# TensorE's expert program as a six-trip loop in an attention and mixture-of-experts kernel

**Trace summary.** How to read it: one execution, slowest core, us unless ns; L and a number is a source line. 1 busy time by engine, 2 the same in 40 slices (tenths; PEclk the granted TensorE clock), 3 DMA queues, 4 the chain that set the end, 5 groups by cost and what they waited for, 6 DMA issues and landing times. The chain is left out here.

```text
span 3366.5 us, 66014 instructions
## 1 busy us (share of the span) xinstructions
PE 3076.9 (91%) x23334; PEld 2090.1 (62%) x23334; DVE 2665.4 (79%) x4622; ACT 2268.3 (67%) x5009; POOL 872.8 (26%) x930
## 2 busy tenths in 40 slices
PE   6884999999999999999999646999999999999998
PEld 4452343344343434434334225999999999999998
DVE  5436888988888898888888288888888888888886
ACT  2330777777877777777787626776667666766674
POOL 0002111111111111111111101444554455445544
PEclk9995999999999999999999875999999999999999
DMA  7771111111111111011110051656655665566562
GB/s 262 211 238 54 48 52 52 52 37 31 38 52 52 52 49 32 30 47 52 52 52 2 32 206 63 228 215 230 229 214 217 230 230 212 218 225 233 213 215 89
DMA packets 113534, 424.59 MB, mean 126 GB/s; under 512 B 29814, under 2 KB 31872, under 8 KB 82496
## 3 DMA queue, kind: packets, MB, share of 16 engines
q1 hardware_dynamic: 87648, 367.14, 30.7%
q0 software_dynamic: 24992, 52.29, 4.9%
q10 hardware_dynamic: 576, 1.05, 0.1%
HBM read 337.20 MB, written 85.79 MB: 126 GB/s over the span
## 5 line engine op out<-in xcount | busy, mean ns | idle before, releaser
L601 ACT ACTIVATE probs<-scores 128x512 f32<-128x512 f32 (+3 forms) x2560 | 1227.0, 532 | 417.8 <-PE scores L746 368.3
L617 DVE TENSOR_REDUCE maxima<-fill 128x2 f32<-128x1024 f32 x768 | 908.7, 1221 | 104.9 <-PE fill L699 98.9
L746 PE MATMUL scores<-Q,K 50*128 50x512 f32 (+3 forms) x2560 | 595.4, 461 | 73.9 <-ACT probs L601 52.7
L1410 PE MATMUL gu<-x_hi,w_hi 128*128 128x256 f32 x2272 | 643.9, 283 | 1.4 <-DVE x_lo L1342 1.4
L1410 PE MATMUL gu<-x_lo,w_hi 128*128 128x256 f32 x2272 | 643.8, 283 | 0.0
L1410 PE MATMUL gu<-x_hi,w_lo 128*128 128x256 f32 x2272 | 643.7, 283 | 0.0
L746 PEld LDWEIGHTS scores<-Q,K 50*128 50x128 f32 x2560 | 242.8, 185 | 643.2 <-ACT probs L601 606.7
L762 PE MATMUL acc<-probs,V 128*32 128x512 f32 (+3 forms) x5120 | 601.8, 549 | 0.9 <-POOL probs L562 0.9
L1337 DVE TENSOR_TENSOR w_lo<-X,w_hi 128x512 fp32r<-128x512 f32 x852 | 566.3, 685 | 15.3 <-ACT w_hi L1295 1.3
L1295 ACT CAST w_hi<-X 128x512 fp32r<-128x512 f32 x852 | 506.6, 622 | 5.7 <-PEq L874 5.7
L1312 ACT ACTIVATE X<-gu 128x256 f32<-128x256 f32 x568 | 218.2, 384 | 394.9 <-PE gu L1410 394.9
(11 more groups left out here) (198 smaller groups left out, 3850.9 us busy)
## 6 DMA issues: line engine op xcount, KB each, us to landing
X<-wi_gate_in SPq DMA_DIRECT2D x71, 1024.0 KB, 5.2
X<-wi_up_in SPq DMA_DIRECT2D x71, 1024.0 KB, 8.5
X<-wo_in SPq DMA_DIRECT2D x71, 1024.0 KB, 10.8
qparts<-parts SPq DMA_DIRECT2D x128, 128.0 KB, 2.2
kparts<-parts SPq DMA_DIRECT2D x128, 128.0 KB, 2.3
vstore<-vst SPq DMA_DIRECT2D x16, 1024.0 KB, 4.3
Q<-qparts SPq DMA_DIRECT2D x128, 128.0 KB
K<-kparts SPq DMA_DIRECT2D x128, 128.0 KB
```

What stands on the lines that cost most here:

```text
L601: nc.scalar.activation(probs[:, s % NP, h, c0:CH], scores[:, bank(s * QH + h, par, SB, NS * QH), c0:CH], ACT.Exp, scale=SCALE).then_inc(pr ...
L617: last = nc.vector.tensor_reduce(maxima[:, g, :, hp, t4, part], both, AXX, ALU.max)
L746: last = mm(scores[:, bank(n + a, par, SB, NS * QH), c0:CH], K[r0:r0 + KROWS, par, kt // 4, hp, kt % 4 * P:(kt % 4 + 1) * P], Q[r0:r0 + KR ...
L1410: last = mm(gu[:, f % GU_BUFS, a], w[sw][:, n % 2, a, k, f * P:(f + 1) * P], x[sx][:, k], start=(a == 0 and j == 0), stop=(j == len(todo) ...
```

**Timings so far.**

| what | value |
|---|---|
| median of 3 runs | 3371.88 us (3370.82 to 3380.31) |
| profiled execution | 3368.24 us, span 3366.5 us |
| PE busy | 3076.9 us, 91% of the span |
| DVE, ACT, POOL busy | 2665.4, 2268.3, 872.8 us |
| first expert matmul to the end of the span | 2094.81 to 3366.5 us |

**Reference program.**

```python
# x_flat: 8192 tokens x 256; E = 8 experts, F = 1024, capacity 1280, TOP_K = 2
for k in range(TOP_K):
    disp = zeros((E, capacity, D)).at[eid, pos_c].add(where(valid, x_flat, 0.0))
    gate = silu(einsum('ecd,efd->ecf', disp, wi_gate))
    up = einsum('ecd,efd->ecf', disp, wi_up)
    expert_out = einsum('ecf,edf->ecd', gate * up, wo)
    out = out + where(valid, ew * expert_out[eid, pos_c], 0.0)
```

**Change tried.** Unit 0 is written out, then a hardware loop of 6 trips runs units 1 to 60, ten to a trip, and units 61 to 70 are written out. Inside the loop the unit's number is a register expression, `trip * BODY + i`, and so is every semaphore count that is waited for; buffer halves are picked by the constant `i`, whose parity is the unit's. The matmuls, their operands and their order stay the same, and only TensorE's program is touched.

```diff
+    LOOPS, BODY = 6, 10
...
-                def turn(n):
-                    pe.wait_ge(x_in[n % 2], (n // 2 + 1) * 16 * UT)
+                def turn(n, i=0):
+                    pe.wait_ge(x_in[i % 2], ((n - i % 2) * 8 + 16) * UT)
                     at_least(pe, x_lo_done, n)
...
-                            last = nc.tensor.transpose(xp[:, k, t * P:(t + 1) * P], xg[:, n % 2, t, k * P:(k + 1) * P], ident[:])
+                            last = nc.tensor.transpose(xp[:, k, t * P:(t + 1) * P], xg[:, i % 2, t, k * P:(k + 1) * P], ident[:])
...
-                def unit(n):
+                def unit(n, i, more=True):
...
-                                last = mm(gu[:, f % GU_BUFS, a], w[sw][:, n % 2, a, k, f * P:(f + 1) * P], x[sx][:, k],
+                                last = mm(gu[:, f % GU_BUFS, a], w[sw][:, i % 2, a, k, f * P:(f + 1) * P], x[sx][:, k],
...
-                    if n + 1 < UNITS:
-                        turn(n + 1)
+                    if more:
+                        turn(n + 1, i + 1)
...
-                            last = mm(yp[:, t, 0:D], h[sh][:, f, t * P:(t + 1) * P], wd[sw][:, n % 2, f],
+                            last = mm(yp[:, t, 0:D], h[sh][:, f, t * P:(t + 1) * P], wd[sw][:, i % 2, f],
...
-                for n in range(UNITS):
-                    unit(n)
+                unit(0, 0)
+                with pe.Fori(0, LOOPS) as trip:
+                    for i in range(1, BODY + 1):
+                        unit(trip * BODY + i, i)
+                for n in range(LOOPS * BODY + 1, UNITS):
+                    unit(n, n, n + 1 < UNITS)
```

**Estimate beforehand.** The prediction took TensorE alone to bound the expert stage. To 3372 us it added 0 for register work and five jumps of 1.5 us, 7.5 us, giving 3379 us, with a range of 3369 to 3396 us.

**After the run.** Slower: a run takes 1.2% more time than it did.

The changed kernel takes 3418.57 us (median of 4 runs, 3413.40 to 3424.93) beside 3374.84 us for the kernel before, timed with it: a ratio of 1.0119, with a 95% interval of 1.0094 to 1.0144, or 32 to 49 us more. The profiled execution took 3413.40 us, span 3411.7 us.

A forecast was written before the change was run, and what follows sets the result against it.

The forecast's parts named there:

- TensorE alone bounds the stage, so what isn't hidden counts one for one.: Expert stage: TensorE busy 200.00 us in 200; whatever the loop adds and its queue doesn't hide lengthens the kernel equally.
- The arithmetic and the waits on registers cost nothing.: Expert loop: register arithmetic ahead of some 24 waits a unit, priced at 0 as in the projection loop.
- Five jumps, and a long body may have to be fetched again at each.: Expert loop's jumps back: body of some 12 instruction packets of 16 KB, beginning perhaps refetched; 1.5 us each, 7.5 us.
- The fetch takes about 4.4 us, from the landing times of small transfers.: At each jump back: small transfers land in 2.7 to 6.1 us, about 4.4 in the middle, taken for the fetch.
- The last token tile's 24 matmuls, 2.9 us, are queued ahead of the jump and cover that much of the fetch.: End of each trip: 24 matmuls follow the last wait and can be queued ahead, set against the fetch at 2.9 us.
- Nothing follows the gap.: After each jump back: the estimate of 1.5 us open a jump held no term for a slow restart.
- The strongest argument given for a slower kernel: At each jump: short queue, fetch behind 1 MB weight loads; 5 us each, 25 us, 3397 us; slower by over 0.3%: 0.41.

**Why the prediction was wrong: each jump cost 7.3 us, not 1.5.**

The forecast was 3379 us, within 3369 to 3396; 3418.57 us were measured. **The main cause is that at each of five taken jumps back the beginning of the loop's body had to be fetched again for TensorE: the branch lasted 6.0 to 7.1 us, TensorE stood for 4.2 to 5.3 us of it (23.3 us in all), and then ran 96 matmuls in 14.1 us instead of 11.5 because its clock had fallen (13.0 us in all).** Together that is 36.3 us, and the expert stage grew from 1271.7 to 1308.3 us. With the loop made one trip of 60 units, so that no jump is taken, the stage was back at 1271.7 us and the time at 0.9999 of before.

- *TensorE alone bounds the stage, so what isn't hidden counts one for one.* Right: the 36.3 us read at the jumps are the 36.6 us of the stage.
- *The arithmetic and the waits on registers cost nothing.* Right: a loop of 15 trips of four units executes 961 more instructions than the kernel before and its stage lasts 1271.4 us.
- *Five jumps, and a long body may have to be fetched again at each.* Right, and the change's ten units a trip are on the dear side. A taken branch lasts 0.21 us over two or four units (about 40 and 81 KB) and 6 to 7 us over six or ten (121 and 202 KB). The Trainium skill, in "Runtime: NRT & Kernel Launch", section "Instruction fetch mechanics", says that a taken branch whose target isn't in the current two-page window forces a fetch before execution goes on. The traces agree on the fetch, with one 16 KB instruction packet in each of the change's five branches; they do not agree on a window of two such pages, for 81 KB were held. The same section of the Trainium skill gives PE a store of 128 KiB. The six-unit body's 121 KB were not held, so by these runs less of it than that serves a jump back.
- *The fetch takes about 4.4 us, from the landing times of small transfers.* This failed. It took 6.0 to 7.1 us, because the loop was cut where the next 3 MB of weights start to move: the DMA engines were at 97% or more in all five branches. The instruction packet started only 3.7 to 4.8 us after the branch began. With those loads held back until after the jump, and nothing else altered, it started after 0.9 to 1.5 us, the branch took 3.4 to 3.9 us and the time was 1.0042 of before. I had taken the middle of two medians over a stage in which the traffic comes in bursts, for an event that always falls into the burst; the same view of 2200 to 2400 us also has `X<-out`, which lands in 6.8 us and was left out.
- *The last token tile's 24 matmuls, 2.9 us, are queued ahead of the jump and cover that much of the fetch.* Put too high: 2.2 us were covered, some 18 matmuls, and again 2.2 us with the jump moved into the middle of a unit. How far the sequencer runs ahead was set by the queue, not by where the last wait stood.
- *Nothing follows the gap.* This failed too. The slow restart was put at nothing without a reason, and it was over a third of the loss. The granted clock was 1.00 before the gap and 0.50 (1.2 GHz) after it, for 2.6 us more in the next block.
- By terms, one jump: 6.5 - 2.2 + 0.4 (branch end to first matmul, 2306.8 to 2307.19 us) = 4.7 us of gap, and 2.6 us of clock, 7.3 us; I had 4.4 - 2.9 = 1.5. The strongest argument given for a slower kernel had the fetch stand behind the weight loads and put 5 us on a jump, 3397 us, just outside the stated range. It had the mechanism and the size of the gap, and lacked the clock.

The timed difference, 43.7 us, is 7 us over the stage's growth. Its interval, 32 to 49 us, holds 36.6, and the earlier stages vary by up to 18 us from profile to profile with the same program, so nothing more is read from it.

**What to carry to other kernels.**

Ask of a loop on the engine that bounds the kernel whether its body still lies in the instruction store at the jump: on TensorE here 81 KB of body cost nothing and 121 KB cost 7 us a jump (one run each). If it must be longer, count branch time minus the queued work (2.2 us here), then add what the clock takes after the gap, and keep large loads away from the jump: holding them back cut the loss from 36.6 to 13.6 us, and moving the jump to the middle of a unit, away from them, cut it to 13.2 us. In a trace, look up the loop's own line among the sequencer's instructions; the list of waits calls such a gap "issue", or blames the semaphore that comes next.

**What I had not expected of the hardware.**

A taken branch on TensorE's sequencer lasted 0.21 us over a body that is held and 6 to 7 us over one that is not, with 3.3 to 4.0 us where the DMA engines were 7 to 37% busy: even at 7% it took 3.4 us, more than the 2.2 us that the queue covers. At the jumps with weight loads running, the wait until the 16 KB instruction packet started was 3.7 to 4.8 us, and without them 0.9 to 1.7 us; the packet's own time was 0.9 to 1.4 us at either.

The length of a gap alone did not decide whether the clock fell. With the loads held back the granted clock came down behind gaps of 2.00 and 2.12 us and not behind those of 1.60, 1.69 and 1.96 us. With the jump moved to the middle of a unit it came down behind 1.78 and 1.94 us and not behind 1.54, 1.58 and 2.26 us. Behind the change's gaps of 4.2 to 5.3 us it came down five times of five. And a short loop spares traffic, 119 instruction packets instead of 184, though here no time came of it.
